# Two layer norms' row scales computed on GpSimd, and two waits of the scans placed half a step earlier

**Profiler page.** One profiled execution on the slowest core, in us unless ns is written; L12 is line 12 of the kernel. 1 busy time (PEld: TensorE's weight loads), 2 busy tenths in 40 slices (PEclk: granted clock), 3 DMA queues, 4 the chain that ended last, 5 costly groups with the idle time before them and its releaser, 6 DMA issues.

```text
span 2873.5 us, 49634 instructions
## 1 busy us (share of the span) xinstructions
PE 2563.9 (89%) x13746; PEld 2133.6 (74%) x13746; DVE 2318.4 (81%) x4059; ACT 2224.4 (77%) x4150; POOL 1934.6 (67%) x1894
## 2 busy tenths in 40 slices
PE   4476999999999998999999998999999899998887
PEld 3355887877877777777777787777778777787765
DVE  4499889797887979788796988879798887979631
ACT  3576888988787888878778887888888787898643
POOL 0377677777676777767676776777677677777722
PEclk7688999999999999999999999999999999999998
DMA  9211233333233323323333232233333232333232
GB/s 365 65 38 41 89 117 114 109 110 115 78 103 108 122 97 108 114 82 100 111 108 111 95 111 98 100 104 115 112 101 108 95 100 97 116 117 107 89 115 91
DMA packets 113135, 307.07 MB, mean 107 GB/s; under 512 B 19392, under 2 KB 39104, under 8 KB 112832
## 3 DMA queue, kind: packets, MB, share of 16 engines
q1 hardware_dynamic: 112832, 303.45, 31.3%
HBM read 274.57 MB, written 20.45 MB: 103 GB/s over the span
## 4 chain that ended last, share of the span: by engine, by line
PE 43%; DVE 22%; issue 15%; ACT 13%; POOL 3%; DMA 2%; DVEq 1%; SPq 1%; ACTq 0%; POOLq 0%
PE bank L1054 23%; DVE h L1322 10%; PE ysum L1091 7%; ACT decay L876 4%; PE bank L993 4%; PE bank L973 3%; DVE raw_a L1262 2%; PE bank L1039 2%; POOL drive L678 2%; DVE bank L1177 1%; ACT L730 1%; DVE gate L1256 1%; PE bank L1070 1%; PE bank L1015 1%; PE bank L982 1%
## 5 line engine op out<-in xcount | busy, mean ns | idle before, releaser
L678 POOL TENSOR_TENSOR drive<-b_all,du 128x512 f32<-128x512 f32 x1024 | 1306.2, 1286 | 520.4 <-DVE h L1322 492.7
L1322 DVE TENSOR_TENSOR_SCAN h<-decay,state,drive 128x256 f32<-128x256 f32 x2048 | 1375.4, 731 | 174.9 <-ACT decay L876 86.9
L876 ACT ACTIVATE decay<-delta,a_neg 128x256 f32<-128x256 f32 x2048 | 873.0, 466 | 127.2 <-DVE h L1322 82.1
L1091 PE MATMUL ysum<-ident,h 128*128 128x128 f32 x4096 | 560.4, 277 | 37.8 <-DVE h L1322 30.2
L1091 PEld LDWEIGHTS ysum<-ident,h 128*128 128x128 f32 x4096 | 479.9, 142 | 124.6 <-DVE h L1322 64.5
L1054 PE MATMUL bank<-b_hi,ring 128*128 128x512 f32 x1024 | 426.3, 416 | 7.2 <-POOL b_lo L654 7.2
L1054 PE MATMUL bank<-b_lo,ring 128*128 128x512 f32 x1024 | 412.9, 403 | 0.0
L1054 PE MATMUL bank<-a_hi,ring 128*128 128x512 f32 x1024 | 406.9, 397 | 3.7 <-POOL a_lo L654 1.3
L1054 PE MATMUL bank<-a_lo,ring 128*128 128x512 f32 x1024 | 400.0, 391 | 0.0
L654 POOL TENSOR_TENSOR a_lo<-raw_a,a_hi 128x1024 fp32r<-128x1024 f32 x128 | 304.5, 2380 | 112.1 <-ACT a_hi L850 65.9
L1039 PE MATMUL bank<-fx,ring 128*128 128x512 f32 x1024 | 275.1, 409 | 31.6 <-DVE raw_a L1262 20.5
(11 more groups left out here) (107 smaller groups left out, 3542.0 us busy)
## 6 DMA issues: line engine op xcount, KB each, us to landing
ring<-w_scratch SPq DMA_DIRECT2D x320, 512.0 KB, 3.4
b_all<-b_scratch SPq DMA_DIRECT2D x128, 512.0 KB, 5.1
ring<-w_scratch SPq DMA_DIRECT2D x64, 256.0 KB, 2.7
w_scratch<-kept SPq DMA_DIRECT2D x20, 512.0 KB, 13.2
x_tok<-in_L_attn_x SPq DMA_DIRECT2D x32, 256.0 KB, 3.0
stage<-in_L_ffn_h_w SPq DMA_DIRECT2D x16, 512.0 KB, 9.2
xr_old<-xr_new SPq DMA_DIRECT2D x16, 512.0 KB, 4.4
out<-xr_old SPq DMA_DIRECT2D x32, 256.0 KB, 4.8
```

What stands on the lines that cost most here:

```text
L678: nc.gpsimd.tensor_tensor(drive[:, j % PAIRS], b_all[:, st:st + 2, :], du[:, g:g + 1, :].broadcast_to([P, 2, T]), ALU.mult).then_inc(drive ...
L876: nc.scalar.activation(decay[decay_slot(t)][:, k], delta[:, g, :], ACT.Exp, scale=a_neg[:, g, st:st + 1]).then_inc(decay_done, 1)
L1091: mm = nc.tensor.matmul(ysum[:, g % 2, c, :], h[:, i % HS, 2 * second + k, c * P:(c + 1) * P], ident[:], start=first, stop=(i % NQ == NQ - ...
L1322: nc.vector.tensor_tensor_scan(h[:, i % HS, 2 * second + k, :], decay[decay_slot(t)][:, k], drive[:, j % PAIRS, k, :], state[:, b, g, st:s ...
```

**Starting point.**

| | before |
|---|---|
| time, median of three | 2874.95 us |
| profiled execution: its own time, its span | 2875.3 us, 2873.5 us |
| granted TensorE clock, mean of the span | 0.962 |
| busy: PE, DVE, ACT, POOL | 2563.9 (89%), 2318.4 (81%), 2224.4 (77%), 1934.6 us (67%) |
| chain that ended last, by engine | PE 43%, DVE 22%, issue 15%, ACT 13%, POOL 3% |
| ACT operation on `rs`, 128x2, median | 196 and 203 ns |
| DVE operations on `rs`, 128x2, median, five of them | 161 to 169 ns each |
| DVE `rs` 128x4 at L1298, L1300: min / median / max | 153/1118/1130, 161/1222/2387 ns |
| idle time ahead of POOL drive L678 | 520.4 us, of it 492.7 until DVE h L1322 |
| idle time ahead of DVE h L1322 | 174.9 us, of it ACT decay 86.9, POOL drive 64.8, POOL state 6.5, PE ysum 4.7 |

**Computes.**

```python
def _layernorm(x, eps=1e-05):
    m = jnp.mean(x, axis=-1, keepdims=True)
    v = jnp.var(x, axis=-1, keepdims=True)
    return (x - m) / jnp.sqrt(v + eps)

# attn_ref: x (2, 4096, 256), d_inner 512, d_state 16
xh, z = split(x @ W_in + b_in)
xh = silu(causal depthwise conv of 4 taps over xh + conv_b)
B = (xh @ W_x + b_x)[..., 16:]
delta = softplus(xh @ W_dt + b_dt)
h = exp(delta * A) * h + delta * B * xh          # for each token, 512 x 16 states
y = (h.sum(-1) + xh * D) * silu(z)
attn = y @ W_out + b_out

# ffn_ref: hidden 1024, each _tlin(x, w, s) is x @ w.T * s
h = silu(_tlin(x, w1, s1)) * _tlin(x, w2, s2)
h = gelu(_tlin(h, h1, s)); h = gelu(_tlin(h, h2, s))
ffn = _tlin(h, w3, s3)

x = _layernorm(x + attn(x))
x = _layernorm(x + ffn(x))
```

**Patch.** The Newton step and the product with the mean move from VectorE to GpSimd, rewritten with tensor-by-tensor products and constants in tiles; the variance plus epsilon is taken four times as large, on ScalarE, in place of an addition on VectorE. The wait for the summed states now stands at the last scan of the step before, the wait for the kept state at the second scan of the step before. The program for weights that do not fit the reduced format (the `else` branch, not taken with these inputs) now reads them in full precision instead of in two parts; the one taken does as before in that respect.

```diff
-    ("RESIDUAL", 0): 37, ("SCALE", 0): 46, ...        # DVE_AT
-    ("RESIDUAL", 1): 69, ("SCALE", 1): 76, ... "SCALE2": 153,
+    ("SCALE", 0): 46, ("SCALE", 1): 76, "SCALE2": 153,  # POOL_AT
...
+            def scale_rows(tile, made, k, link, mean, ready, count):
+                pool.wait_ge(made, 3 * k + 3)
+                nc.gpsimd.tensor_tensor(tile[:, 1], tile[:, 2], tile[:, 2], ALU.mult).then_inc(link, 1)
+                pool.wait_ge(link, 5 * k + 1)
+                nc.gpsimd.tensor_tensor(tile[:, 1], tile[:, 1], tile[:, 0], ALU.mult).then_inc(link, 1)
+                pool.wait_ge(link, 5 * k + 2)
+                nc.gpsimd.tensor_tensor(tile[:, 1], three[:, 0:count], tile[:, 1], ALU.subtract).then_inc(link, 1)
+                pool.wait_ge(link, 5 * k + 3)
+                nc.gpsimd.tensor_tensor(tile[:, 3], tile[:, 1], tile[:, 2], ALU.mult).then_inc(link, 1)
+                pool.wait_ge(link, 5 * k + 4)
+                nc.gpsimd.tensor_tensor(tile[:, 4], mean, tile[:, 3], ALU.mult).then_inc(link, 1)
+                pool.wait_ge(link, 5 * k + 5)
+                nc.gpsimd.tensor_tensor(tile[:, 4], nought[:, 0:count], tile[:, 4], ALU.subtract).then_inc(ready, 1)
...
             def root(e, b):
...
-                act.wait_ge(var_ready, n + 1)
-                nc.scalar.activation(rs[:, 1], rs[:, 0], ACT.Ln).then_inc(rs_ln, 1)
-                act.wait_ge(rs_ln, 2 * n + 1)
+                act.wait_ge(var_ready, TB * n + TB)
+                nc.scalar.activation(rs[:, 1], mv[:, :, 1], ACT.Ln, bias=eps4[:], scale=4.0).then_inc(rs_ln, 1)
+                nc.scalar.activation(rs[:, 0], mv[:, :, 1], ACT.Identity, bias=eps4[:], scale=4.0).then_inc(rs_ln, 1)
+                act.wait_ge(rs_ln, 3 * n + 2)
                 nc.scalar.activation(rs[:, 2], rs[:, 1], ACT.Exp, scale=-0.5).then_inc(rs_ln, 1)
...
             def residual(e, b):
...
-                    nc.vector.bn_aggr(mv[:, c], stats[:, c]).then_inc(norm_link, 1)
-                dve.wait_ge(norm_link, link + 2 * TB)
-                nc.vector.tensor_scalar(rs[:, 0], mv[:, :, 1], LN_EPS, None, ALU.add).then_inc(var_ready, 1)
+                    nc.vector.bn_aggr(mv[:, c], stats[:, c]).then_inc(var_ready, 1)
-
-            def scale_rows(e, b):
-                dve.wait_ge(rs_ln, 2 * n + 2)
-                nc.vector.tensor_tensor(rs[:, 1], rs[:, 2], rs[:, 2], ALU.mult).then_inc(norm_link, 1)
-                nc.vector.scalar_tensor_tensor(rs[:, 1], rs[:, 0], -0.5, rs[:, 1], ALU.mult, ALU.mult)
-                nc.vector.scalar_tensor_tensor(rs[:, 3], rs[:, 1], 1.5, rs[:, 2], ALU.add, ALU.mult)
-                nc.vector.scalar_tensor_tensor(rs[:, 4], mv[:, :, 0], -1.0, rs[:, 3], ALU.mult, ALU.mult)
...
             def period(p):                              # VectorE
-                        if not second:
-                            wait(dve, h_summed, 2 * (STEPS * n + i + 1 - HS))
-                            wait(dve, saved, STEPS * n + i + 1 - HS)
                         j = 2 * i + second
                         dve.wait_ge(drive_done, 2 * STEPS * n + j + 1)
                         dve.wait_ge(decay_done, STEPS * Q * n + 2 * j + 2)
                         for k in range(2):
+                            if k == 1:
+                                if second:
+                                    wait(dve, h_summed, 2 * (STEPS * n + i + 2 - HS))
+                                else:
+                                    wait(dve, saved, STEPS * n + i + 2 - HS)
```

More of the change, by code:

```diff
@@ L65 @@
     ("GATE_Y", 0, 0): 25, ("CONV", 0, 0): -29, ("SOFTPLUS", 0, 0): -6, ("GATE_Y", 0, 1): 34, ("CONV", 0, 1): -28,
[L66 to L73, removed]
+    ("SOFTPLUS", 0, 1): 5, ("RESIDUAL", 0): 37, ("FX", 0): 53, ("GATE_Y", 1, 0): 54, ("CONV", 1, 0): 9,
+    ("SOFTPLUS", 1, 0): 28, ("GATE_Y", 1, 1): 67, ("CONV", 1, 1): 10, ("SOFTPLUS", 1, 1): 41, ("RESIDUAL", 1): 69,
+    ("FX", 1): 81, ("GATE", 0): 82, ("VALUE", 0): 85, ("GATE", 1): 82, ("VALUE", 1): 86, ("GATE", 2): 83,
+    ("VALUE", 2): 85, ("GATE", 3): 84, ("VALUE", 3): 91, ("GATE", 4): 89, ("VALUE", 4): 94, ("GATE", 5): 92,
+    ("VALUE", 5): 94, ("GATE", 6): 91, ("VALUE", 6): 97, ("GATE", 7): 92, ("VALUE", 7): 96, "OUT": 148,
+    ("HIDDEN", 1, 1): 103, ("HIDDEN", 1, 3): 105, ("HIDDEN", 1, 5): 109, ("HIDDEN", 1, 7): 113,
+    ("HIDDEN", 2, 1): 129, ("HIDDEN", 2, 3): 131, ("HIDDEN", 2, 5): 138, ("HIDDEN", 2, 7): 139,
 }
@@ L212, in build @@
         flag = sb("flag", [1, 1], mybir.dt.int32)
+        three = sb("three", [P, 2 * TB])
+        nought = sb("nought", [P, 2 * TB])
+        eps4 = sb("eps4", [P, 1])
         x_tok = sb("x_tok", [P, 2, TB, DM])
@@ L306, in build @@
         r_ready = sem("r_ready")
+        consts_ready = sem("consts_ready")
         norm_link = sem("norm_link")
@@ L309, in build @@
         rs_ln = sem("rs_ln")
+        rs_link = sem("rs_link")
         rs_ready = sem("rs_ready")
@@ L325, in build @@
         rs_ln2 = sem("rs_ln2")
+        rs_link2 = sem("rs_link2")
         rs_ready2 = sem("rs_ready2")
@@ L394, in by_flag @@
             with eng.If(count == 0):
+                program(0)
+            with eng.Else():
                 program(1)
-            with eng.Else():
-                program(2)
         with nc.Block() as block:
@@ L450, in _, with rest @@
                 sp.wait_ge(flag_ready, 1)
-                def rest(parts):
-                    if parts == 1:
+                def rest(exact):
+                    if not exact:
                         sp.sem_inc(sp_passed, 1)
@@ L514, in rest @@
                             dve.wait_ge(turned, TURNS + t + 1)
-                            nc.vector.tensor_tensor(part, turned_bank(t, width), part.bitcast(F32), ALU.subtract
-                                                    ).then_inc(rest_ready, 1)
+                            nc.vector.tensor_copy(part.bitcast(F32), turned_bank(t, width)).then_inc(rest_ready, 1)
                 by_flag(dve, rest)
@@ L560, in _, with program, load_chunk @@
         def _(sp):
[L561 to L565, removed]
+            def program(exact):
+                def load_chunk(at):
+                    _, wide = chunk_at(at)
+                    sp.dma_start(ring[:, at % SLOTS, 0:wide].bitcast(F32), w_scratch[exact][at][:, 0:wide]
                                  ).then_inc(w_loaded[at % SLOTS], 16)
                 def refill(e, chunk):
[L570 to L578, removed]
+                    at = chunk + SLOTS
+                    if at < CHUNKS:
+                        load_chunk(at)
+                    elif not (isinstance(e, int) and e == LAST):
+                        load_chunk(at - CHUNKS)
+                for c in range(SLOTS):
+                    load_chunk(c)
                 def period(p):
@@ L638, in _ @@
             nc.gpsimd.memset(carry[:], 0.0).then_inc(zeroed, 1)
-            pool.wait_ge(zeroed, 2)
+            nc.gpsimd.memset(three[:], 3.0).then_inc(zeroed, 1)
+            nc.gpsimd.memset(nought[:], 0.0).then_inc(zeroed, 1)
+            nc.gpsimd.memset(eps4[:], 4 * LN_EPS).then_inc(consts_ready, 1)
+            pool.wait_ge(zeroed, 4)
             pool.wait_ge(weights_in, WEIGHTS)
@@ L709, in period @@
                                                     .broadcast_to([P, TB, DM]), ALU.add).then_inc(r_ready, 1)
+                        e = due(p, t, POOL_AT["SCALE", b])
+                        if e is not None:
+                            scale_rows(rs, rs_ln, 2 * e + b, rs_link, mv[:, :, 0], rs_ready, TB)
+                    e = due(p, t, POOL_AT["SCALE2"])
+                    if e is not None:
+                        scale_rows(rs2, rs_ln2, e, rs_link2, mv2[:, :, 0], rs_ready2, 2 * TB)
                     for layer in range(3):
@@ L725, in _ @@
             act.wait_ge(a_ready, 1)
+            act.wait_ge(consts_ready, 1)
             away = [False]
@@ L853, in root2 @@
                 use_exp()
-                act.wait_ge(var_ready2, e + 1)
-                nc.scalar.activation(rs2[:, 1], rs2[:, 0], ACT.Ln).then_inc(rs_ln2, 1)
-                act.wait_ge(rs_ln2, 2 * e + 1)
+                act.wait_ge(var_ready2, 2 * TB * e + 2 * TB)
+                nc.scalar.activation(rs2[:, 1], mv2[:, :, 1], ACT.Ln, bias=eps4[:], scale=4.0).then_inc(rs_ln2, 1)
+                nc.scalar.activation(rs2[:, 0], mv2[:, :, 1], ACT.Identity, bias=eps4[:], scale=4.0
+                                     ).then_inc(rs_ln2, 1)
+                act.wait_ge(rs_ln2, 3 * e + 2)
                 nc.scalar.activation(rs2[:, 2], rs2[:, 1], ACT.Exp, scale=-0.5).then_inc(rs_ln2, 1)
@@ L949, in _, with program, operand, weights @@
         def _(pe):
[L950 to L954, removed]
+            def program(exact):
+                def operand(ap):
+                    return ap.bitcast(F32) if exact else ap
+                def weights(e, at):
+                    pe.wait_ge(w_loaded[at % SLOTS], 16 * (CHUNKS // SLOTS * e + at // SLOTS + 1))
```

(75 more changed lines are left out.)

**Predicted.** The prediction took VectorE to bound the stretch around the second norm's chain, with TensorE having only 2.76 us to give back. Its terms: 2875 - 43 (VectorE) + 3 (ScalarE) + 10 (GpSimd and waits) = 2845 us, range 2812 to 2880.

**Outcome.** The edit cost 0.69% of the run time.

The changed kernel took 2894.27 us (median of 4 runs, 2891.82 to 2898.99), against 2874.28 us before on the same chip: a ratio of 1.0069 with a 95% interval of 1.0052 to 1.0086. It is 0.7% slower. The profiled execution took 2891.82 us with a span of 2890.0 us; its mean granted TensorE clock was 0.952, where it had been 0.962.

What follows compares the result with a forecast made beforehand.

Steps and rivals of the forecast that it cites:

- the charge of 10 us: GpSimd's six-operation chains three times a period plus the earlier wait for the kept state: 10 us added for both.
- The time it needs for the chain: GpSimd's six operations at a norm, estimated at 1.5 us with the gaps, three times a period.
- The other side: GpSimd stands at half-step 46 for ScalarE's root at 47, delaying 46's scans about 3 us: about 2895 us; slower, chance 0.17.
- like at the other norms: Stalls similar to the one of about 3 us at half-step 46, at the other norms, passed on to TensorE.
- The gain on VectorE: Four small operations and the epsilon addition leave VectorE at each norm: 2.7 us a period on the path, 43 us.
- The bound of 2.76 us from TensorE's slack: Around the second norm's chain TensorE has only 2.76 us to give back, so the gain was taken as 2.7 us a period.
- The first norms: A period's two first norms free about 0.8 us each on VectorE, but lie partly where it is not full.
- The moved waits: The kept state's earlier wait needs GpSimd a drive and copy further ahead, about 1.5 us; the sums' wait changes nearly nothing.
- ScalarE: One more operation of about 0.2 us at each of 48 norms: 10 us busy, perhaps a third on the path, 3 us.

**Why the prediction was wrong.**

The forecast was 2845 us with a range of 2812 to 2880: a gain of 43 us from VectorE's freed time, less 3 us for one more ScalarE operation at each norm and 10 us for GpSimd's six operations at each norm and the moved waits. The kernel took 2894.27 us, 20 us more than before.

**The main cause.** GpSimd takes its instructions in order, and the change puts into its list, at half-step 46, a chain that needs ScalarE's root, which ScalarE has in its list at 47 behind a gelu and two table loads. In a traced middle period GpSimd stood 8.39 us there and made no drive product, and VectorE then stood 4.57 us for the drive of half-step 47. The step from the scans of 46 to those of 47 grew from 2.18 to 5.96 us in every middle period. With ScalarE's root alone moved from 47 to 45 the changed kernel took 2828.1 us, 66 us less and 1.6% faster than the kernel before; the same move in the kernel before gave 2874.9 us, no change. With only that one chain put back on VectorE the changed kernel took 2825.53 us.

**Which step failed.** It was the charge of 10 us for GpSimd's chains and the moved waits together, argued from "an engine that mostly waits for scans". What stands in its place is the stall: 3.8 us in each middle period, some 60 us over 16 periods, and 66 us given back when it was removed. The 492.7 us that GpSimd spent waiting for scans are not spare time at every place: they are its lead, up to four half-steps of drives made ahead. The time it needs for the chain (1.5 us by estimate; 1.55 us measured) was right and beside the point. What counted was when its input arrives. The profile before held what was needed for more. The two tables put the root behind the gelu, and the timeline shows how long that takes: GpSimd had ended drive 46 at 1680.89 and the root was ready at 1688.91, 8.0 us later. VectorE, which took the root in that kernel, came to it at 1688.95 and lost nothing by it.

**The other side** was named, with this stall of about 3 us a period, 2895 us and a chance of only 0.17 for slower. The stall's place was right and its size near (3.8 us measured), its path was not: the prediction had the scans of 46 wait for a kept state behind the chain, but GpSimd keeps that state before it makes drive 46, ahead of the chain, and what came late was the drive of 47. That 2895 is so near 2894.27 us is in part luck. 16 periods of 3 us are only 5 us more than the gain of 43, and the "like at the other norms", which was to give the rest, measured 1.0 us or less a chain in the middle periods.

**The gain on VectorE** was forecast as 2.7 us a period on the path, 43 us in all, and this was right in its mechanism and near in its size. The step across the second norm's chain, from the scans of half-step 25 to those of 26, got 3.0 us shorter (6.41 to 3.44 us). With the root moved, eleven middle periods (the fifth to the fifteenth) took 164.5 us on average in place of 168.2, 3.7 less, and the moved waits alone made them 0.6 us shorter in the kernel before. The bound of 2.76 us from TensorE's slack was a little tight. The first norms were misjudged. VectorE's busy time fell by 108.7 us (2318.4 to 2209.7), more than the 73 us or so that 47 us for the second norm and 0.8 us for each of 32 first norms come to. These two groups of the kernel before (busy us, mean ns, idle before) show that a first norm's first two products took 949 and 654 ns on average, not 162:

```profile
L1233 DVE TENSOR_TENSOR rs<-rs 128x2 f32<-128x2 f32 x32 | 30.4, 949 | 0.3
L1235 DVE SCALAR_TENSOR_TENSOR rs<-rs 128x2 f32<-128x2 f32 x32 | 20.9, 654 | 1.1
```

The median of 162 ns stood beside a maximum of 1990, and I went by the median. Yet this bought next to nothing: the slow chains are sequence 1's, at half-step 12, and from the scans of 12 to those of 13 both kernels take 5.67 us. Busy time that leaves an engine counts only where the next scan waits for it.

**The moved waits** were charged with part of the 10 us, because I took the kept state to need one more drive and a copy first. That was a misreading of the order: the state that is now waited for at the second scan of a half-step is kept by GpSimd before it makes the drive that the first scan of the same half-step has already waited for. Alone, the moved waits made the kernel before 8.5 us faster (2866.58 us); why is open.

**ScalarE** got 12.6 us more busy time (2224.4 to 2237.0) where 10 were expected. What of it lies on the path was not measured apart; with the stall out of the way the kernel gained 1.6 to 1.7% in spite of it, so it did not decide anything.

**What to carry to other kernels.**

When an operation moves to another engine's list, ask first what that engine makes for others behind it, when it arrives at the moved operation and when the input is there, and only then how long it takes. A late input costs nothing on an engine that arrives later still; on one that runs ahead it costs the lead. A busy share of 67% and long waits for the consumer say that the engine is ahead, and one wait on a late producer can spend the lead of several steps. Look in the producer's list for what stands in front of the input, table loads and long activations above all. And for operations whose duration varies, take the mean or the sum; a median hides the half that meets contention.

**What the runs showed of the hardware.**

A VectorE product of two or four columns of the norm's rows took about 162 ns or over 1.1 us in the kernel before, and which of the two went with GpSimd. At one second norm the first product (1.11 us) began while a drive product ran and the next one (1.23 us) fell beside the second drive; the two together ended at 1465.88, and the two drives at 1465.85. Counted over the trace, of the 144 such operations (all six lines that read and write the rows alone) 59 took over 1.1 us, and every one of them began while a GpSimd product ran; of the 85 that took at most 165 ns, 83 began while none ran and two in the last 0.15 us of one. The Trainium skill has this in "SBUF — State Buffer", section "SBUF: two separate sides": the two engines share a pair of ports as an exclusive lock for the whole instruction, which a VectorE operation with two SBUF inputs takes part in when the GpSimd operation reads SBUF. The trace agrees in these operations; no run here changed the operands to test it. The same products on GpSimd took 190 to 204 ns each in the changed kernel, never more, and started some 270 ns apart.

ScalarE's logarithm took a median of 284 ns in the changed kernel, where it reads the variance out of pairs and takes its bias from a tile, and 196 ns before with neither. Which of the two makes the difference was not tried. The Trainium skill ("ScalarE: Activation LUTs", section "What ACT_TABLE_LOAD costs") gives 186 ns plus 0.833 ns per element with constants in the instruction and about 93 ns more for each operand by pointer. An estimate from that page for two elements is 188 ns without a pointer and 281 ns with one, within 8 and 3 ns of the two medians.

TensorE's gap of 2.5 us behind the stall ended at 1707.26, and from 1707.3 to 1710.7 the granted clock stood at 0.50, 1.2 in place of 2.4 GHz, which makes the mean of 0.91 in that 20 us window; with the stall removed the same window showed 1.00. The whole span's mean went from 0.952 back to 0.959. The clock is a consequence here: it came back with a change that touches ScalarE's order alone.
